# A two-layer decoder on one core: layer 0's experts of chunk c + 2 between the parts of the chain to the next sequences, and GpSimd sums the products of v and k

## The chip, the cores and the metric

The kernel runs on one core of a Trainium2 chip. The metric is the device time of one execution in microseconds (us); lower is better. TensorE (PE) multiplies matrices, VectorE (DVE) and GpSimd (POOL) work elementwise and reduce, ScalarE (ACT) evaluates functions, SyncE (SP) starts transfers. Each engine runs its own list of instructions strictly in order; semaphores order the engines against each other.

## What is computed

x has 4 batches of 512 tokens with 128 features. Six blocks are added to it in turn, each behind a layer norm: in layer 0 causal self-attention, attention with a context, and a mixture of 8 experts (width 512, top 2 of a softmax); in layer 1 a recurrence, attention with 77 context rows, and a mixture of 8 experts with a shared one. What matters here is layer 0's mixture and layer 1's recurrence:

```python
# layer 0, mixture of experts
probs = softmax(x @ router_w + router_b);  top_v, top_i = top_k(probs, 2)
h = gelu(einsum('btd,edf->ebtf', x, w1));  y = einsum('ebtf,efd->ebtd', h, w2)
out = einsum('bte,ebtd->btd', gates[..., :E], y) + gates[..., E:] * x
# layer 1, recurrence: r, w, k, v, a, b, g are projections of x and of the token before
def step(S, (r, w, k, v, a, b)):          # S: 8 x 8 for each of 16 heads and 4 batches
    Sa = einsum('bhvk,bhk->bhv', S, a)
    S = S * exp(w)[:, :, None, :] + Sa[..., None] * b[:, :, None, :] + v[..., None] * k[:, :, None, :]
    return S, einsum('bhvk,bhk->bhv', S, r)
```

## The kernel before, in words

After layer 0's two attentions (to about 640 us) tokens are handled in 4 chunks of 128 (NT = 4), all 4 batches at once, so a chunk is 512 columns.

**Layer 0's experts.** pe_route0 transposes the normed chunk (part 0) and computes the router's logits (part 1). pe_up0 makes an expert's hidden layer in four matmuls of 512 columns into two banks in turn, from the third on each waits for ScalarE's Gelu of the one two before (act_gelu0, which also issues the loads of weights two experts ahead). pe_down0 makes the output in 32 short matmul steps, one instruction pair for each. dve_add0 adds it to x_sb with the gate, in four instructions (L844). The up part of expert e + 2 follows the down part of expert e.

**The recurrence.** The state of a chunk runs in quads: four tokens are folded into one step. pool_fold, pe_fold, dve_fold and act_fold (j = 2, 3, 4) prepare that folding for a chunk from its seven projections; before them come the norm (dve_norm_stats, pool_norm, dve_norm_apply), the mixes (dve_rec_mix), the projections, the sums of squares and their inverse roots (dve_rec_norms, dve_rec_inverse), spread over heads and multiplied in (dve_rec_units). SyncE then writes the results to DRAM and reads them back with one partition for each head and half of v (sp_rec): the sequences of the chunk. In this text this is the chain to the next sequences.

A quad of dve_steps is four VectorE instructions, each waiting for the one before: state times a and w (L1135), a reduce (L1138), times b (L1141), and a reduce over nine terms into the new state (L1145): the decayed state, four products with b, and four products of v and k. GpSimd makes the latter for a block of four quads (16 tokens) at once, one block ahead (pool_inputs, L1113), in two buffers. It also makes the products with r for the block before (pool_products, L1161 to L1176), which VectorE reduces to the output after the third quad of each block (L1188, dve_outputs).

**The order.** It is written out by hand, per engine. VectorE's list for chunk c is a row of dve_steps(dve, c, t0, t1) with other work between them: experts 4 to 7 of chunk c + 1 up to token 32; then the norm of chunk c + 1 and its chain, up to the last fold at token 92; the router of chunk c + 2 beside the folds, and its experts 0 to 3 from token 96 on. The output of chunk c - 1 (dve_out1_...) also stands in the list. TensorE's and ScalarE's lists have the same sequence: 4 experts, output, the whole chain, 4 experts. GpSimd's loop has one turn for each block: products of the last block, inputs of the next, then what belongs to k, the number of the block in its chunk (norm of chunk c + 1 at k == 2, norm of c + 2 at k == 3, folds at k == 4 and 5).

Of the kernel before, what the change touches and what calls it, by code (L numbers as in the profile page):

```python
# [13 lines left out]
ALU = mybir.AluOpType  # L14
# [27 lines left out]
def decoder(nc, io, out):  # L42
    with ExitStack() as ctx:
# [244 lines left out]
        NORMS = "f0 f1 r0 r1 f2 r2 f3 r3 z0 z1 z2 m0 z3 m1 m2 m3".split()  # L288
# [569 lines left out]
        def act_gelu0(act, c, e):  # L858
# [6 lines left out]
            for n in range(NF):  # L865
# [6 lines left out]
                    "pr rp yw wp dot tmp upd rdot cd vk prod sum outer step oprod osum oscr oT mean cen osq var sd oinv ospread on gn gated bias wo res", at=norm_turn("r"))  # L872
# [12 lines left out]
        def pe_rec_turn(pe, c):  # L885
            pe.wait_ge(f.shift, max(2, c + 1))
            if c:
                pe.wait_ge(r.unit, 2 * c)
            pe_norm(pe, c, r)

        def pe_rec(pe, c):
            for n in range(7):
# [9 lines left out]
                pe.matmul(ring[n % 3], w1a[:, n, :], xi[:, n % 3, :], start=True, stop=True).then_inc(r.proj, 1)  # L902
            for k in range(2):
# [3 lines left out]
            m.then_inc(r.n2, 1)  # L907
            pe.wait_ge(r.inv, c + 1)
# [38 lines left out]
        def act_rec(act, c):  # L947
# [15 lines left out]
            act.activation(gate_T[:, c % 2, :], ring[G_ % 3], ACT.Sigmoid).then_inc(r.kept, 1)  # L963
            act.wait_ge(r.n2f, c + 1)
# [140 lines left out]
        def pool_inputs(pool, blk):  # L1105
# [3 lines left out]
            if blk >= 2:  # L1109

                pool.wait_ge(r.step, (blk - 1) * QB)
            wide = [P, QB, Q, I, DH]
            pool.tensor_tensor(terms[:, buf, :, 2 * Q + 1:3 * Q + 1, :, :],  # L1113
                               v_of(blk).rearrange("p i (q j) -> p q j i", j=Q).unsqueeze(4).to_broadcast(wide),
                               seq_of(blk, K_).rearrange("p k (q j) -> p q j k", j=Q).unsqueeze(3).to_broadcast(wide), ALU.mult).then_inc(r.vk, 1)

        def dve_steps(dve, c, t0, t1):

            for n in range((c * P + t0) // Q, (c * P + t1) // Q):
# [25 lines left out]
                dve.tensor_reduce(hist[:, buf, q, :, :], terms[:, buf, q, Q:3 * Q + 1, :, :].rearrange("p x i k -> p i k x"), AX.X,  # L1145
# [1045 lines left out]
        def _(pe):  # L2191
# [19 lines left out]
            pe_rec(pe, 0)  # L2211
            for e in (1, 2, 3):
                pe_fold(pe, 0, e + 1)
                pe_down0(pe, 1, e)
                pe_up0(pe, 1, e + 2)
            for c in range(NT):


                if c + 1 < NT:
                    for e in range(4, E0):  # L2220
                        pe_down0(pe, c + 1, e)
                        if e + 2 < E0:
                            pe_up0(pe, c + 1, e + 2)
                if c in (1, 2):
                    for part in ("mean", "var", "spread", "wo"):
                        pe_out1(pe, c - 1, part)
                if c + 1 < NT:
                    pe_rec_turn(pe, c + 1)
                    if c == 2:
                        pe_ctx1(pe)  # L2230
                    pe_rec(pe, c + 1)
                    pe_fold(pe, c + 1, 2)
                    if c + 2 < NT:
                        pe_route0(pe, c + 2, 0)
                    pe_fold(pe, c + 1, 3)
                    if c + 2 < NT:
                        pe_route0(pe, c + 2, 1)
                        pe_up0(pe, c + 2, 0)
                    pe_fold(pe, c + 1, 4)
                if c + 2 < NT:  # L2240
                    pe_up0(pe, c + 2, 1)
                    for e in range(4):
                        pe_down0(pe, c + 2, e)
                        pe_up0(pe, c + 2, e + 2)
# [481 lines left out]
```

## Time and profile before

| | us |
|---|---|
| median of 3 runs | 1512.78 |
| lowest and highest | 1500.32, 1517.42 |
| the profiled execution | 1510.49 |
| its span | 1508.7 |
| TensorE busy, share | 1267.3, 84% |
| VectorE busy, share | 958.9, 64% |
| ScalarE busy, share | 651.5, 43% |
| GpSimd busy, share | 425.8, 28% |

Busy shares are means over stages of different kinds. The recurrence runs from 768 to 1317 us; chunk 0 ends at 882, chunk 1 at 1012, chunk 2 at 1163. Chunk 3 runs beside layer 1's attention.

### The profile page before, as it was taken

What the parts mean: (1) busy time and instruction counts of PE and PEld (TensorE: products, weight loads), DVE (VectorE), ACT (ScalarE), POOL (GpSimd) and SP (SyncE); (2) the same over time, 40 slices, a digit from 0 to 9 for tenths busy, and PEclk for the clock granted to TensorE, in tenths of its full rate; (3) what the DMA queues carried; (4) which work ended last, traced back from release to release, by engine and by line L of the source; (5) the groups of instructions that cost most, each with busy time, mean ns of one, the idle gap of its engine ahead of it and who ended that gap; (6) DMA issues with size and microseconds to landing.
All of it is one profiled execution on the core that took longest, in us unless ns stands there. A gap on an engine that the chain in (4) does not pass through costs nothing.

```text
span 1508.7 us, 24116 instructions
## 1 busy us (share of the span) xinstructions
PE 1267.3 (84%) x8732; PEld 714.5 (47%) x8732; DVE 958.9 (64%) x2471; ACT 651.5 (43%) x1330; POOL 425.8 (28%) x711
## 2 busy tenths in 40 slices
PE   4999999999999999798954796696736798768877
PEld 2344444444444443575642474365416686645421
DVE  6566666666665660214269789788865777746665
ACT  0355565565665655234212332141214444625655
POOL 2132332000000000100436644744563212312434
PEclk8799999999999999699977896698755656665865
DMA  3000000000000001121430440161032200020111
GB/s 103 16 3 16 17 19 2 17 2 18 2 17 2 2 2 57 46 70 49 107 72 7 108 126 7 36 156 50 7 81 39 70 1 8 1 78 1 65 64 70
DMA packets 55893, 60.86 MB, mean 40 GB/s; under 512 B 6448, under 2 KB 41296, under 8 KB 54592
## 3 DMA queue, kind: packets, MB, share of 16 engines
q1 hardware_dynamic: 47464, 44.24, 11.3%
q10 hardware_dynamic: 8312, 15.09, 3.4%
q8 instruction: 70, 1.15, 0.3%
q14 instruction: 47, 0.39, 0.1%
HBM read 45.22 MB, written 8.26 MB: 35 GB/s over the span
## 4 chain that ended last, share of the span: by engine, by line
PE 31%; DVE 11%; POOL 6%; issue 5%; ACT 5%; SPq 1%; DMA 1%; ACTq 0%; POOLq 0%; DVEq 0%
PE st_bank L785 6%; PE st_bank L775 3%; PE pv_bank L775 3%; ACT p L1562 2%; PE st_bank L1458 2%; PE st_bank L1439 1%; DVE terms L1141 1%; DVE terms L1135 1%; DVE hist L1145 1%; PE mix_bank L1458 1%; PE st_bank L1787 1%; PE smax_bank L902 1%; POOL xi L1044 1%; PE st_bank L1472 1%; DVE sums L1138 1%
## 5 line engine op out<-in xcount | busy, mean ns | idle before, releaser
L643 ACT ACTIVATE probs<-st_bank 128x512 f32<-128x512 f32 (+3 forms) x576 | 271.8, 524 | 205.9 <-PE st_bank L470 204.6
L470 PE MATMUL st_bank<-q_t,k_t 32*128 32x512 f32 (+4 forms) x1152 | 306.9, 569 | 0.3 <-ACT probs L643 0.2
L450 PE MATMUL smax_bank<-k_t,q_t 32*128 32x512 f32 (+3 forms) x490 | 178.8, 568 | 6.3 <-DMA k_t<-qk_f 5.6
L494 PE MATMUL pv_bank<-probs,v_aug 128*32 128x256 f32 (+5 forms) x2048 | 155.9, 377 | 2.4 <-ACT heads_T L655 1.8
L470 PEld LDWEIGHTS st_bank<-q_t,k_t 32*128 32x128 f32 (+1 forms) x1152 | 104.8, 179 | 97.8 <-ACT probs L643 47.8
L450 PE MATMUL mix_bank<-k_t,q_t 32*128 32x512 f32 (+3 forms) x270 | 140.2, 600 | 0.2 <-DVE turn_a L567 0.2
L785 PEld LDWEIGHTS st_bank<-down,hidden 128*128 128x128 f32 x1024 | 123.3, 198 | 23.6 <-DVE x_sb L844 11.7
L450 PE MATMUL st_bank<-k_t,q_t 32*128 32x512 f32 (+3 forms) x264 | 133.9, 588 | 0.0
L785 PE MATMUL st_bank<-down,hidden 128*128 128x128 f32 x1024 | 123.6, 281 | 10.6 <-DVE x_sb L844 10.6
L668 POOL TENSOR_SCALAR sdev<-meanvar 128x4 f32<-128x4 f32 x24 | 7.3, 305 | 384.0 <-DVE meanvar L545 384.0
L585 DVE TENSOR_REDUCE mx<-smax_bank 128x1 f32<-128x512 f32 x127 | 84.1, 685 | 40.1 <-PE smax_bank L450 20.7
L494 PEld LDWEIGHTS pv_bank<-probs,v_aug 128*32 128x32 f32 (+1 forms) x2048 | 40.9, 108 | 143.8 <-ACT probs L643 63.4
L693 POOL TENSOR_SCALAR_AFFINE_SELECT probs<-probs 128x256 f32<-128x256 f32 x128 | 52.6, 411 | 151.6 <-ACT probs L643 151.6
L868 ACT ACTIVATE hidden<-st_bank 128x512 f32<-128x512 f32 x64 | 38.2, 597 | 114.5 <-PE st_bank L775 114.4
L1145 DVE TENSOR_REDUCE hist<-terms 128x32 f32<-128x288 f32 x128 | 83.1, 649 | 4.4
L1161 POOL TENSOR_TENSOR o_prod<-hist,seqs 128x96 f32<-128x96 f32 x31 | 14.0, 452 | 252.7 <-DVE hist L1145 252.7
L844 DVE SCALAR_TENSOR_TENSOR x_sb<-st_bank,gates,x_sb 128x128 f32<-128x128 f32 x128 | 35.9, 343 | 72.6 <-PE st_bank L785 72.6
L775 PE MATMUL st_bank<-x_T,up 128*128 128x512 f32 x128 | 75.0, 670 | 6.1 <-ACT hidden L868 6.0
L775 PE MATMUL pv_bank<-x_T,up 128*128 128x512 f32 x128 | 69.6, 627 | 0.0
L1141 DVE TENSOR_TENSOR terms<-sums,seqs 128x128 f32<-128x128 f32 x128 | 65.6, 512 | 4.4
L1562 ACT ACTIVATE p<-p,neg 128x77 f32<-128x77 f32 x192 | 49.1, 346 | 44.3 <-DVE neg L1524 44.3
L582 DVE CUSTOM_DVE_ANT_0 junk<-smax_bank,later 128x128 bf16<-128x128 f32 (+3 forms) x118 | 50.6, 451 | 25.6 <-PE mix_bank L450 12.8
(386 smaller groups left out, 2701.4 us busy)
## 6 DMA issues: line engine op xcount, KB each, us to landing
w_all<-scr_w SPq DMA_DIRECT2D x8, 1024.0 KB, 6.1
up<-in_up ACTq DMA_DIRECT2D x28, 256.0 KB, 2.9
down<-in_down ACTq DMA_DIRECT2D x28, 256.0 KB, 3.2
seqs<-scr_seq SPq DMA_DIRECT2D x24, 256.0 KB, 7.2
scr_seq<-dense SPq DMA_DIRECT2D x16, 256.0 KB, 2.4
seq_aw<-scr_aw SPq DMA_DIRECT2D x8, 320.0 KB, 9.1
q_t<-qk_f SPq DMA_DIRECT2D x32, 64.0 KB, 2.1
scr_aw<-sq SPq DMA_DIRECT2D x4, 320.0 KB, 3.0
```

What stands on the lines that cost most here:

```text
L450: m = pe.matmul(to[:, 0:w], q_t[at, g, qt * P:(qt + 1) * P], k_t[at, g, 0:w], start=True, stop=True)
L470: pe.matmul(score_banks[u % 3][0:kn, 0:T - q0], k_t[at, g, k0:k0 + kn], q_t[at, g, q0:T], start=True, stop=True).then_inc(a.st, 1)
L494: m = pe.matmul(pv_bank[32 * j:32 * j + 32, q0 + at:q0 + at + w], v_aug[0:kn, kt, 4 * g + j, :], probs[0:kn, (2 * v + j // 2) % NPR, j % 2 ...
L582: dve.tensor_tensor_reduce(junk[:, (2 * p + k) % 4, 0:w], src[:, 0:w], later[:, T - w:T], 1.0, -3e38, ALU.add, ALU.max, mx[:, G % 2, qt, j ...
L585: dve.tensor_reduce(mx[:, G % 2, qt, j:j + 1], src, AX.X, ALU.max).then_inc(a.mx_done, 1)
L643: act.activation(probs[0:kn, q % NPR, k, 0:T - q0], score_banks[u % 3][0:kn, 0:T - q0], ACT.Exp).then_inc(a.ex, 1)
L693: pool.affine_select(tri, tri, [[0, 2], [1, P]], ALU.is_ge, zero, base=0, channel_multiplier=-1).then_inc(a.cut, 1)
L775: pe.matmul(up_bank[k % 2], up0[:, g % WS, n * P:(n + 1) * P], x0_T[:, :], start=True, stop=True).then_inc(f.up, 1)
L785: m = pe.matmul(y_bank[g % 2][:, b * P:(b + 1) * P], hidden[:, g % 2, n, b * P:(b + 1) * P], down0[:, g % WS, n, :], start=(n == 0), stop= ...
L1141: dve.tensor_tensor(terms[:, buf, q, Q + 1:2 * Q + 1, :, :], sums[:, buf, q, :, :].unsqueeze(3).to_broadcast(wide), seq_of(blk, B_)[:, :, ...
L1145: dve.tensor_reduce(hist[:, buf, q, :, :], terms[:, buf, q, Q:3 * Q + 1, :, :].rearrange("p x i k -> p i k x"), AX.X, ALU.add).then_inc(r. ...
L1562: act.activation(p1[:, b % 2, h, :], p1[:, b % 2, h, :], ACT.Exp, bias=neg1[:, b % 2, h:h + 1]).then_inc(z.ex, 1)
```

## The change

Two things. First, after its product GpSimd adds the four products of a quad in two steps (512 elements, then an add of 256, then one of 128), in a new buffer vk, and writes one term instead of four, so L1145 sums 6 terms instead of 9. Second, the lists of all engines are rearranged. Experts 4 and 5 of chunk 1 come before the first quad. In each chunk c < 2 the norm and the router of chunk c + 2 come first, experts 6 and 7 of chunk c + 1 stand beside them, and experts 0 to 5 of chunk c + 2 stand between the parts of the chain of chunk c + 1: output, mixes, sums of squares, spread and folds. On TensorE pe_rec falls into three parts for this, on ScalarE the square root becomes act_rec_root. The norm that starts the chain moves from token 32 to 16.

```diff
-        terms = sr("terms", [P, 2, QB, 3 * Q + 1, DH // 2, DH])
+        vk = sr("vk", [P, QB, Q, DH // 2, DH])
+        terms = sr("terms", [P, 2, QB, 2 * Q + 2, DH // 2, DH])
...
+            wide = [P, HB, I, DH]
+            if blk:
+                pool.wait_ge(r.vk, blk)
+            pool.tensor_tensor(vk[:, :, :, :, :].rearrange("p q j i k -> p (q j) i k"), v_of(blk).rearrange("p i t -> p t i").unsqueeze(3).to_broadcast(wide),
+                               seq_of(blk, K_).rearrange("p k t -> p t k").unsqueeze(2).to_broadcast(wide), ALU.mult).then_inc(r.vkp, 1)
+            pool.wait_ge(r.vkp, 2 * blk + 1)
+            pool.tensor_tensor(vk[:, :, 0:2, :, :], vk[:, :, 0:2, :, :], vk[:, :, 2:4, :, :], ALU.add).then_inc(r.vkp, 1)
+            pool.wait_ge(r.vkp, 2 * blk + 2)
+            pool.tensor_tensor(terms[:, buf, :, 2 * Q + 1, :, :], vk[:, :, 0, :, :], vk[:, :, 1, :, :], ALU.add).then_inc(r.vk, 1)
...
-                dve.tensor_reduce(hist[:, buf, q, :, :], terms[:, buf, q, Q:3 * Q + 1, :, :].rearrange("p x i k -> p i k x"), AX.X,
+                dve.tensor_reduce(hist[:, buf, q, :, :], terms[:, buf, q, Q:2 * Q + 2, :, :].rearrange("p x i k -> p i k x"), AX.X,
```

TensorE's list for one chunk after the change (all lines added; `before` is c > 0, `second` is c + 2 < NT; the conditions are left out):

```diff
+                    pe_route0(pe, c + 2, 0)
+                pe_down0(pe, c + 1, 6)
+                    pe_route0(pe, c + 2, 1)
+                    pe_up0(pe, c + 2, 0)
+                pe_down0(pe, c + 1, 7)
+                    pe_up0(pe, c + 2, 1)
+                    pe_out1(pe, c - 1, "mean")
+                    pe_down0(pe, c + 2, 0)
+                    pe_out1(pe, c - 1, "var")
+                    pe_up0(pe, c + 2, 2)
+                pe_rec_turn(pe, c + 1)
+                    pe_out1(pe, c - 1, "spread")
+                    pe_down0(pe, c + 2, 1)
+                    pe_out1(pe, c - 1, "wo")
+                    pe_up0(pe, c + 2, 3)
+                    pe_ctx1(pe)
+                pe_rec_proj(pe, c + 1)
+                    pe_down0(pe, c + 2, 2)
+                    pe_up0(pe, c + 2, 4)
+                pe_rec_sums(pe, c + 1)
+                    pe_down0(pe, c + 2, 3)
+                    pe_up0(pe, c + 2, 5)
+                pe_rec_spread(pe, c + 1)
+                pe_fold(pe, c + 1, 2)
+                    pe_down0(pe, c + 2, 4)
+                    pe_up0(pe, c + 2, 6)
+                pe_fold(pe, c + 1, 3)
+                    pe_down0(pe, c + 2, 5)
+                    pe_up0(pe, c + 2, 7)
+                pe_fold(pe, c + 1, 4)
```

VectorE's list for one chunk after the change, cut to its core (the numbers are tokens):

```diff
+                    dve_norm_stats(dve, c + 2, f, chunk(c + 2))
+                dve_steps(dve, c, 0, 4)
+                    dve_norm0(dve, c + 2)
+                dve_steps(dve, c, 4, 8)
                 dve_add0(dve, c + 1, 6)
+                dve_steps(dve, c, 8, 12)
+                    dve_route0_logits(dve, c + 2)
+                dve_steps(dve, c, 12, 16)
                 dve_add0(dve, c + 1, 7)
...
                 dve_norm_stats(dve, c + 1, r, chunk(c + 1))
+                    dve_route0(dve, c + 2)
+                dve_steps(dve, c, 16, 20)
+                    dve_skip0(dve, c + 2)
+                dve_steps(dve, c, 20, 24)
+                dve_norm_apply(dve, c + 1, r, chunk(c + 1))
...
+                    dve_add0(dve, c + 2, 0)
...
+                    dve_add0(dve, c + 2, 1)
                 dve_steps(dve, c, 36, 40)
+                dve_rec_mix(dve, c + 1, range(4))
+                dve_steps(dve, c, 40, 44)
...
+                dve_rec_mix(dve, c + 1, range(4, 7))
...
                 dve_steps(dve, c, 48, 52)
+                    dve_add0(dve, c + 2, 2)
+                dve_rec_norms(dve, c + 1)
                 dve_steps(dve, c, 52, 56)
+                dve_rec_inverse(dve, c + 1)
                 dve_steps(dve, c, 56, 60)
+                    dve_add0(dve, c + 2, 3)
                 dve_rec_units(dve, c + 1)
+                dve_steps(dve, c, 60, 68)
                 dve_fold(dve, c + 1, 2)
+                dve_steps(dve, c, 68, 72)
+                    dve_add0(dve, c + 2, 4)
+                dve_steps(dve, c, 72, 80)
                 dve_fold(dve, c + 1, 3)
+                dve_steps(dve, c, 80, 84)
+                    dve_add0(dve, c + 2, 5)
+                dve_steps(dve, c, 84, 88)
                 dve_fold(dve, c + 1, 4)
+                    dve_steps(dve, c, 88, P)
```

ScalarE's list follows: both parts of act_route0(c + 2) at the head of the chunk, then act_gelu0 of experts 0 to 7 of chunk c + 2 between the output's square and root, the turn, act_rec, act_rec_root and the folds. On GpSimd the norm of chunk c + 2 moves to k == 0, the norm of chunk c + 1 and pool_rec_before to k == 1, fold 2 to k == 3, folds 3 and 4 to k == 4, pool_clear1 (chunk 2 alone) stays at k == 2; pool_norm(1, z) moves from k == 7 to 6. In chunk 2 the masked scores of layer 1 (dve_masked1) stand one quad earlier.

## Rows read from the trace of the kernel before

**Rows 1.** windows: us, busy (instructions) by engine, clock, DMA, GB/s

```profile
740.00:768.00 28.00, 23.02 (x124) 15.55 (x124) 2.12 (x6) 7.95 (x14) 1.32 (x1) 0.97 0.92 192
...
768.00:882.00 114.00, 70.94 (x303) 45.90 (x304) 100.65 (x236) 27.02 (x42) 66.63 (x111) 0.78 0.26 62
...
882.00:1012.00 130.00, 101.68 (x456) 67.46 (x456) 108.92 (x248) 36.58 (x57) 68.74 (x121) 0.80 0.29 70
...
1012.00:1163.00 151.00, 92.05 (x433) 63.11 (x433) 110.36 (x237) 33.53 (x76) 75.02 (x127) 0.68 0.21 48
```

**Rows 2.** VectorE's waits, chunk 0, then chunk 1: two of each

```profile
DVE esum L807 <- ACT expd L856: 4.2, 1, 4.2
...
DVE x_sb L844 <- PE st_bank L785: 0.2, 1, 0.2
...
DVE x_sb L844 <- PE st_bank L785: 5.5, 4, 1.4
...
DVE x_sb L1257 <- PE st_bank L1232: 0.4, 1, 0.4
```

**Rows 3.** groups by shape, VectorE, 768 to 1163: busy us, mean ns

```profile
L1145 DVE TENSOR_REDUCE hist<-terms 128x32 f32<-128x288 f32 x96 | 62.4, 650 | 3.3
...
L1141 DVE TENSOR_TENSOR terms<-sums,seqs 128x128 f32<-128x128 f32 x96 | 52.7, 549 | 3.3
...
L1135 DVE TENSOR_TENSOR terms<-hist,seq_aw 128x160 f32<-128x160 f32 x95 | 51.2, 539 | 1.4
...
L1138 DVE TENSOR_REDUCE sums<-terms 128x16 f32<-128x128 f32 x96 | 27.5, 286 | 3.3
...
L1188 DVE TENSOR_REDUCE o_seq<-o_prod 128x64 f32<-128x896 f32 x23 | 24.8, 1078 | 0.3 <-POOL o_prod L1176 0.3
...
L844 DVE SCALAR_TENSOR_TENSOR x_sb<-st_bank,gates,x_sb 128x128 f32<-128x128 f32 x80 | 22.4, 343 | 10.7 <-PE st_bank L785 10.7
```

**Rows 4.** groups by shape, GpSimd, 768 to 1163

```profile
L1113 POOL TENSOR_TENSOR terms<-seq_v,seqs 128x512 f32<-128x512 f32 x25 | 38.0, 1522 | 28.6 <-DMA seq_cd<-scr_cd 28.6
...
L1168 POOL TENSOR_TENSOR o_prod<-hist,seqs 128x128 f32<-128x128 f32 x23 | 12.3, 535 | 0.0
```

**Rows 5.** the tile terms: ns least, median, most

```profile
L1141 DVE TENSOR_TENSOR terms<-sums,seqs x128: 372/380/1481, 770.2 to 1316.1; 128x128 f32<-128x128 f32 x128
```

**Rows 6.** timeline of VectorE (start, us, instruction): first masked score

```profile
1142.06 0.48 DVE L1515 TENSOR_TENSOR p<-st_bank,mask1c 128x308 f32<-128x308 f32 x1 [12.25 <-PE st_bank L1439]
```

**Rows 7.** timeline of TensorE, two down parts, an up part between

```profile
887.27 3.73 PE L785 MATMUL st_bank<-down,hidden 128*128 128x128 f32 x32
...
894.37 3.73 PE L785 MATMUL st_bank<-down,hidden 128*128 128x128 f32 x32
```

**Rows 8.** timeline of GpSimd: fold's end, a block's products, inputs

```profile
848.43 1.14 POOL L1054 TENSOR_TENSOR sq<-dense 128x128 f32<-128x128 f32 x1
...
882.65 0.44 POOL L1161 TENSOR_TENSOR o_prod<-hist,seqs 128x96 f32<-128x96 f32 x1 [5.30 <-DVE hist L1145]
...
886.68 1.46 POOL L1113 TENSOR_TENSOR terms<-seq_v,seqs 128x512 f32<-128x512 f32 x1
```

**Rows 9.** timeline of ScalarE: Gelu table and first Gelu

```profile
853.46 1.28 ACT L868 ACT_TABLE_LOAD   x1
...
854.75 0.60 ACT L868 ACTIVATE hidden<-st_bank 128x512 f32<-128x512 f32 x1
```

**Rows 10.** timeline of TensorE: sums of squares; output matmuls' first, last

```profile
813.86 1.95 PE L906 MATMUL mix_bank<-sq,pick_in 128*128 128x128 f32 x16
...
1053.45 0.79 PE L1231 MATMUL st_bank<-bo1a,one_row 1*128 1x128 f32 x2 [5.83 <-DVE o_n L1251]
...
1058.51 0.80 PE L1232 MATMUL st_bank<-w1a,o_n 128*128 128x128 f32 x2
```

**Rows 11.** SyncE's last load of sequences; tile seq_cd, issue to landing

```profile
865.63 0.92 SPq L1007 DMA_DIRECT2D seq_cd<-scr_cd  x1
...
DMA to landing us min/median/max: 6.3/8.5/10.7
```

More of the change, by code:

```diff
@@ L2210, in _ @@
             pe_up0(pe, 1, 2)
-            pe_rec(pe, 0)
-            for e in (1, 2, 3):
-                pe_fold(pe, 0, e + 1)
+            pe_rec_proj(pe, 0)
+            pe_rec_sums(pe, 0)
+            pe_rec_spread(pe, 0)
+            for e in range(1, 6):
+                if e < 4:
+                    pe_fold(pe, 0, e + 1)
                 pe_down0(pe, 1, e)
                 pe_up0(pe, 1, e + 2)
[L2216 to L2240, printed above, removed]
-                    pe_up0(pe, c + 2, 1)
-                    for e in range(4):
-                        pe_down0(pe, c + 2, e)
-                        pe_up0(pe, c + 2, e + 2)
@@ L2321, in _ @@
             dve_rec_units(dve, 0)
-            for e in (1, 2, 3):
-                dve_fold(dve, 0, e + 1)
+            for e in range(1, 6):
+                if e < 4:
+                    dve_fold(dve, 0, e + 1)
                 dve_add0(dve, 1, e)
@@ L2341, in _ @@
+                dve_steps(dve, c, 28, 32)
+                if before:
+                    dve_out1_inverse(dve, c - 1)
                 dve_steps(dve, c, 32, 36)
                 if before:
-                    dve_out1_inverse(dve, c - 1)
+                    dve_out1_norm(dve, c - 1)
+                if second:
+                    dve_add0(dve, c + 2, 1)
                 dve_steps(dve, c, 36, 40)
-                if before:
-                    dve_out1_norm(dve, c - 1)
-                dve_norm_apply(dve, c + 1, r, chunk(c + 1))
@@ L2348, in _ @@
-                dve_steps(dve, c, 40, 48)
+                dve_rec_mix(dve, c + 1, range(4))
+                dve_steps(dve, c, 40, 44)
                 if before:
                     dve_out1_residual(dve, c - 1)
+                dve_rec_mix(dve, c + 1, range(4, 7))
+                dve_steps(dve, c, 44, 48)
+                if not second:
+                    dve_norm_stats(dve, 0, z, chunk(0))
+                    dve_ctx1(dve)
                 dve_steps(dve, c, 48, 52)
-                dve_rec_mix(dve, c + 1, range(4))
@@ L2353, in _ @@
                 if second:
-                    dve_norm_stats(dve, c + 2, f, chunk(c + 2))
-                else:
-                    dve_norm_stats(dve, 0, z, chunk(0))
+                    dve_add0(dve, c + 2, 2)
+                dve_rec_norms(dve, c + 1)
                 dve_steps(dve, c, 52, 56)
-                dve_rec_mix(dve, c + 1, range(4, 7))
+                dve_rec_inverse(dve, c + 1)
                 dve_steps(dve, c, 56, 60)
-                if not second:
-                    dve_ctx1(dve)
```

167 lines of the change are left out of this document (88 added, 79 removed).

## The prediction, on record before the change was run

> **What bounds the kernel now.** I read the table of windows first, cut where the recurrence passes from one chunk to the next. VectorE (DVE) is busy 100.7 of 114 us in chunk 0 and 108.9 of 130 in chunk 1, and only 110.4 of 151 in chunk 2 [rows 1]. TensorE is busy longer in total on the page, but here it waits for VectorE's order. So in chunks 0 and 1 the time is VectorE's work plus what its queue waits for. The waits on VectorE come next: seven in chunk 0 make 8.9 us, eight in chunk 1 make 16.8 [rows 2]. Chunk 1 holds the four 1.4 us waits for experts that run back to back; both have the router's waits (logits, then exponential). Last I read durations by shape. A quad costs 650 + 549 + 539 + 286 ns and a gap of some 0.1 us, 2.13 us in all [rows 3].
>
> **The shorter reduce.** L1145 reads 192 instead of 288 elements for each of 32 outputs. The fixed part is about 0.15 us (128 and 896 contiguous elements take 286 and 1078 ns, so 1.03 ns an element and 0.15 us over); then 288 elements cost 1.73 ns each, and 96 fewer save 0.166 us [rows 3]. The ends are 1.03 ns an element (0.100 us) and a duration in proportion (0.216 us). I take 0.166, since the read keeps its stride.
>
> **GpSimd's two adds.** The product stays at 1.5 us. An add of 256 elements lies between 128 at 0.535 and 512 at 1.52, so 0.86 us, and no more than the 1.52 of the whole product; the second is 0.54 [rows 4]. With two gaps this is 1.5 us a block (1.1 if both cost 0.54, to 2.2), 32 times. It is not free: the first quad waits for it, and VectorE's two-input operations slow down beside GpSimd. L1141 takes 372 ns at least and 1481 at most [rows 5], with a mean of 549. Taking 372 and 420 ns as undisturbed, the excess is 0.3 us a quad against 210 us of GpSimd work under 96 quads [rows 1]: 0.135 us per us. The 35 us added there cost 0.05 us a quad. A quad then falls from 2.13 to 2.0 us, which saves 3.7 us a chunk.
>
> The Trainium skill, "SBUF — State Buffer", section "SBUF: two separate sides", says that VectorE with two SBUF inputs and GpSimd take a port pair as an exclusive lock and "the other fully blocks". The row of L1141 agrees that whole operations wait. Read at its worst, each added microsecond would block one of VectorE, and the sum would grow by some 35 us instead of 5.
>
> **What moves ahead.** Experts 4 and 5 of chunk 1 go into the gap before the first quad, where VectorE is busy 2.1 of 28 us [rows 1] and waits for sequences. That is free. Chunk 2 then opens with two experts instead of four: two additions of four instructions at 0.34 us with their overlap (2.2 us) [rows 3] and about 5 us of waits for experts go, as chunk 1 has 5.5 [rows 2]. The chain to the last sequences and to the scores starts that much sooner. But the first masked score, at 1142.06, waited 12.25 us for the end of that chain [rows 6], and will wait again; one quad more is left to do behind it. Part is given back in the queue that TensorE keeps (8 output matmul pairs, then layer 1's context, then the projections), so I take -5.2 us for chunk 2.
>
> **What the new order adds.** Here each wait is the length of the queue ahead of the awaited thing, less the work that VectorE has meanwhile. An expert's down part is 3.6 us and its up part as long (7.1 us from 887.27 to 894.37 for both) [rows 7].
> 1. dve_norm0 comes after one quad. Its rstd stands on GpSimd behind the previous block's products (882.65 to 886.68, 4.0 us), the next inputs (1.46 + 1.5) [rows 8] and 1.5 us of norm: 8.5 us. Chunk 1: 6.4 us of wait. Chunk 0 has no products ahead: 2.2, plus 1.5 because the first quad itself starts later.
> 2. Expert 6's down stands on TensorE behind the transposes of xn0: 1.1 + 3.6, against one quad and half of norm0: 2.2 us.
> 3. Expert 7's down stands behind pe_up0(c+2, 0), whose third matmul needs ScalarE's first Gelu, which needs the exponential, which needs dve_route0_logits. From there: exponential 0.25 (its table loaded ahead), Gelu table 1.28, Gelu 0.60 [rows 9], two ups 1.8, down 3.6, in all 7.5 us against one quad: 5.5 us.
> 4. Chunk 1 only, the output of chunk 0 (in chunk 2 the same queue holds chunk 1's, from which the row is): after the gate there are eight matmul pairs at 0.73 (1053.45 to 1059.3) [rows 10], an up part and a projection, 10.4 us; VectorE has one addition, one quad and three mixes, 5.3: wait 5.1. With 1.7 before, at the inverse and expert 1: 6.8.
> 5. The sums of squares stand behind expert 2's down and up: 1.6 + 3.6 + 3.6 + 1.95 = 10.7 us after the last mix (the sums' 16 short matmuls begin at 813.86) [rows 10]. VectorE has two quads and an addition: 5.5.
> 6. The spread stands behind expert 3's down and up: 8.3 against 7.4 on VectorE, and its second half: 1.2.
> 7. Folds. fold(3) on GpSimd is behind a block's products and inputs (7 us), fold 3's and fold 4's matmuls on TensorE behind an expert each: 2.2 + 1.2 + 1.6 = 5.0. After fold 4 the block's products are late for o_seq: 1.6.
> 8. Sequences. GpSimd's fold ended at 849.57 (848.43 + 1.14) [rows 8]; the last of SyncE's loads is issued at 865.63 and takes 8.5 us [rows 11]. That is 25 us; with inputs (2.9) the next chunk can start 27.9 us after the fold. VectorE then has ten quads, three o_seq, the fold's end and the 1.6 left: 25.6. It waits 2.3 us at the start of chunks 1 and 2, where it did not wait before.
>
> **The sum.** Chunk 0: 1.5 + 2.2 + 2.2 + 5.5 + 5.5 + 1.2 + 5.0 + 1.6 = 24.7, less the old 8.9 and the quads' 3.7: +12.1. Chunk 1: 2.3 + 6.4 + 2.2 + 5.5 + 6.8 + 5.5 + 1.2 + 5.0 + 1.6 = 36.5, less 16.8 and 3.7: +16.0. Chunk 2: 2.3 - 5.2 = -2.9. Chunk 3 shares its time with layer 1's attention; its quads can save 3.7 or nothing, I take half: -1.9. Together +23.3 us. The profiled execution took 1510.5 us, 2.3 below the median of the three runs: 1533.8 on its scale, 1536 on the median's.
>
> **The rivals.**
> *Half the waits are absorbed.* Items 5 to 8 depend on small differences between two queues, each some 10 us long, and an earlier wait shortens a later one. If half of the 61.2 us is left, the old 25.7 and the quads stand against it: 1536 - 30.6 would be 1505; with three quarters left 1521. I take 1515. For: the same chain ran in the old order with small waits. Against: items 1 and 3 are orders in a queue, nothing can shorten them.
> *VectorE's work decides, and the kernel gets faster.* One mechanism: in chunks 0 and 1 VectorE is 84 to 88% busy, so each experts' wait only uses time that it would have spent in others. New waits equal the old 25.7, quads save 0.117 x 128 = 15.0 and chunk 2 its 5.2: 1492.6. It decides if each of the two chunks has less than the old wait in front of x_sb's additions and the norms, under some 10 us; I count 13 in items 2, 3 and 5 alone.
> *TensorE at half clock.* The granted clock is 1.00 in neither sparse chunk: 0.78 and 0.80, 0.68 in chunk 2 [rows 1]; these are mixes of 2.4 and 1.2 GHz. Experts now run between gaps. At 1.2 GHz a part takes up to 7.2 us instead of 3.6, on some six parts a chunk that VectorE waits behind; if half of these run so, 11 us a chunk: 1558. The Trainium skill ("TensorE: Matmul & The Clock Gate", Part 1) says that "the default state is throttled, and activity releases the throttle"; by it, spreading the experts costs clock, and the sum would be this rival's.
> *The reduce is not shorter*, as the stride or a fixed cost decides: 0.166 us for each of 112 quads (chunk 3 counted half) is lost: 1555.
>
> **Chances.** Forecast 0.42, half clock 0.14, no shorter reduce 0.04, absorbed 0.22, faster 0.18. A measurement of this kernel tells about 1% (15 us) from no change. The forecast and the two above it are slower by over 1%, with a little of the absorbed case: 0.61; faster 0.17; the same 0.22. The range goes from 1494, which leaves out a part of the faster case, to 1560: half clock, or the reduce's lower end (0.066 x 128 = 8 us) and GpSimd's 2.2 us (0.7 x 32 x 0.135 = 3 us) on the forecast's upper side. The signs are mixed, so the likeliest case's own range is 1522 to 1548.
>
> **What the profile after would show.** L1145 at 450 to 520 ns; GpSimd with two new groups of 32 near 0.9 and 0.55 us; VectorE's waits on GpSimd's rstd (L793) near 6 us once, on st_bank (L785) near 5 us ahead of one addition in each of chunks 0 and 1, on mix_bank (L906) over 4 us twice, and a wait of the first quad of chunk 1 or 2 for GpSimd's terms. Chunk 0 lasts 126 us or more, chunk 1 over 140. Wrong would be: those waits under 2 us, so that the chunks end earlier than before; L1135 and L1141 with unchanged means would only help a little.

## The result, and the profile after

| | before | after |
|---|---|---|
| median of 4 runs each | 1511.84 us | 1541.61 us |
| lowest and highest | 1500.32, 1517.42 | 1534.05, 1545.31 |
| the profiled execution | 1510.49 | 1534.05 |
| its span | 1508.7 | 1532.3 |

The ratio after to before is 1.020, with an interval of 1.013 to 1.027. The forecast was 1536. The profiled execution after is the lowest of its four, so its span grew by 23.6 us where the medians grew by 29.8.

The table of windows of the kernel after, cut at the ends of the chunks (from 2 us ahead of the end of the first quad). Columns: window, length, busy us (and instructions) of TensorE, its weight loads, VectorE, ScalarE and GpSimd, granted clock, DMA share, GB/s.

```profile
771.50:900.30 128.80, 85.50 (x406) 56.64 (x406) 96.10 (x232) 35.35 (x55) 74.80 (x126) 0.84 0.28 67
900.30:1049.00 148.70, 99.93 (x504) 71.02 (x504) 103.22 (x247) 38.80 (x59) 78.29 (x137) 0.86 0.23 54
1049.00:1196.60 147.60, 74.92 (x304) 49.85 (x308) 107.79 (x228) 28.68 (x68) 86.03 (x143) 0.57 0.20 45
1196.60:1343.90 147.30, 126.24 (x922) 105.20 (x918) 110.08 (x243) 78.08 (x222) 51.55 (x111) 0.63 0.07 20
```

VectorE has less to do than before and takes longer for it. The same cut of the kernel before, for its first two chunks (a finer cut than [rows 1]):

```profile
769.20:882.60 113.40, 71.54 (x308) 46.50 (x309) 100.19 (x236) 27.02 (x42) 65.43 (x110) 0.79 0.26 62
882.60:1012.20 129.60, 101.28 (x453) 67.06 (x452) 108.56 (x247) 36.58 (x57) 68.74 (x121) 0.80 0.29 70
```

VectorE's work falls by 4.1 and 5.3 us, and the chunks grow by 15.4 and 19.1. What grew is waiting. The table of VectorE's waits in the first two chunks after, chunk 0 first (total us, times, longest us; the first quad's wait of 8.4 for GpSimd's terms belongs to the gap and is left out):

```profile
DVE x_sb L845 <- PE st_bank L786: 13.5, 5, 6.9
...
DVE nrm L935 <- PE mix_bank L909: 5.4, 1, 5.4
DVE dense L946 <- PE mix_bank L917: 3.0, 1, 3.0
DVE xi L1086 <- PE smax_bank L1069: 3.0, 2, 2.4
DVE xn L794 <- POOL rstd L671: 2.0, 1, 2.0
```

```profile
DVE x_sb L845 <- PE st_bank L786: 16.4, 5, 7.1
DVE nrm L935 <- PE mix_bank L909: 5.4, 1, 5.4
DVE xn L794 <- POOL rstd L671: 5.0, 1, 5.0
DVE o_inv L1254 <- ACT o_sd L1278: 4.2, 1, 4.2
DVE xi L929 <- PE smax_bank L903: 3.5, 2, 2.9
DVE dense L946 <- PE mix_bank L917: 3.1, 1, 3.1
```

All rows of the two tables make 28.2 and 40.8 us, where the kernel before had 8.9 and 16.8 [rows 2]. So the waits grew by 43.3 us and the work fell by 9.4. In chunks 2 and 3 the time fell by 3.8 and 6.2 us. The groups by shape, 769 to 1196 us, to be read against [rows 3] and [rows 4]:

```profile
L1153 DVE TENSOR_TENSOR terms<-sums,seqs 128x128 f32<-128x128 f32 x96 | 55.6, 579 | 3.3
L1147 DVE TENSOR_TENSOR terms<-hist,seq_aw 128x160 f32<-128x160 f32 x95 | 53.6, 564 | 2.1
L1157 DVE TENSOR_REDUCE hist<-terms 128x32 f32<-128x192 f32 x95 | 46.1, 485 | 3.3
```

```profile
L1122 POOL TENSOR_TENSOR vk<-seq_v,seqs 128x512 f32<-128x512 f32 x25 | 37.1, 1483 | 32.5 <-DMA seq_cd<-scr_cd 32.4
...
L1125 POOL TENSOR_TENSOR vk<-vk 128x256 f32<-128x256 f32 x25 | 19.9, 795 | 2.0
...
L1127 POOL TENSOR_TENSOR terms<-vk 128x128 f32<-128x128 f32 x25 | 12.3, 491 | 2.0
```

The reduce went from 650 to 485 ns; the two products of a quad went up by 30 and 25 ns. A quad is 0.11 us shorter.

### The profile page after: what moved, and what is told of

Its sections match the earlier page's. It is cut to its first block, busy times and chain, and to the rows that moved or that the text cites. A ratio compares the mean times of both kernels' runs of the same rounds, so it can differ in the third digit from the quotient of the medians.

```text
span 1532.3 us, 24176 instructions
## 1 busy us (share of the span) xinstructions
PE 1251.6 (82%) x8724; PEld 711.0 (46%) x8732; DVE 945.1 (62%) x2471; ACT 654.5 (43%) x1333; POOL 464.8 (30%) x775
## 4 chain that ended last, share of the span: by engine, by line
PE 26%; DVE 14%; POOL 7%; ACT 5%; issue 3%; DMA 2%; SPq 2%; ACTq 0%; another core or an unknown queue 0%; POOLq 0%; DVEq 0%
PE st_bank L786 5%; PE st_bank L776 2%; DVE terms L1147 2%; DVE terms L1153 2%; PE pv_bank L776 2%; ACT p L1574 2%; DVE hist L1157 1%; PE st_bank L1470 1%; DVE o_seq L1200 1%; PE st_bank L1451 1%; DVE sums L1150 1%; PE mix_bank L1470 1%; PE st_bank L1799 1%; PE smax_bank L903 1%; POOL o_prod L1177 1%
## 5 line engine op out<-in xcount | busy, mean ns | idle before, releaser
L786 PEld LDWEIGHTS st_bank<-down,hidden 128*128 128x128 f32 x1024 | 129.2, 206 | 10.0 <-issue 9.2
L786 PE MATMUL st_bank<-down,hidden 128*128 128x128 f32 x1024 | 129.4, 289 | 0.0
L776 PE MATMUL st_bank<-x_T,up 128*128 128x512 f32 x128 | 72.1, 646 | 10.5 <-ACT hidden L869 10.4
L1153 DVE TENSOR_TENSOR terms<-sums,seqs 128x128 f32<-128x128 f32 x128 | 69.6, 544 | 4.4
L1147 DVE TENSOR_TENSOR terms<-hist,seq_aw 128x160 f32<-128x160 f32 x127 | 68.1, 536 | 2.6
L1574 ACT ACTIVATE p<-p,neg 128x77 f32<-128x77 f32 x192 | 49.1, 346 | 43.3 <-DVE neg L1536 43.3
```

What stands on the lines that cost most here:

```text
L776: pe.matmul(up_bank[k % 2], up0[:, g % WS, n * P:(n + 1) * P], x0_T[:, :], start=True, stop=True).then_inc(f.up, 1)
L786: m = pe.matmul(y_bank[g % 2][:, b * P:(b + 1) * P], hidden[:, g % 2, n, b * P:(b + 1) * P], down0[:, g % WS, n, :], start=(n == 0), stop= ...
L1147: dve.tensor_tensor(terms[:, buf, q, 0:Q + 1, :, :], prev.unsqueeze(1).to_broadcast(wide), by.unsqueeze(2).to_broadcast(wide), ALU.mult).t ...
L1153: dve.tensor_tensor(terms[:, buf, q, Q + 1:2 * Q + 1, :, :], sums[:, buf, q, :, :].unsqueeze(3).to_broadcast(wide), seq_of(blk, B_)[:, :, ...
L1574: act.activation(p1[:, b % 2, h, :], p1[:, b % 2, h, :], ACT.Exp, bias=neg1[:, b % 2, h:h + 1]).then_inc(z.ex, 1)
```

## The experiments

"Ratio" is to the kernel before on the same chip, with its interval. "Chunks" are the four lengths from the first quad's end to the ends of the chunks, in the profiled execution: 111.3, 129.7, 151.4, 153.6 before (sum 545.9) and 126.8, 148.7, 147.6, 147.4 after (570.4).

**1. The sum on GpSimd alone.** The order of before, with GpSimd's product and two adds of the change, the terms tile cut to match, and this:

```diff
-                dve.tensor_reduce(hist[:, buf, q, :, :], terms[:, buf, q, Q:3 * Q + 1, :, :].rearrange("p x i k -> p i k x"), AX.X,
+                dve.tensor_reduce(hist[:, buf, q, :, :], terms[:, buf, q, Q:2 * Q + 2, :, :].rearrange("p x i k -> p i k x"), AX.X,
```

> The old order with the new sum on GpSimd alone. Queue theory (the loss is all in the order): VectorE's quads get cheaper as they did in the changed kernel (hist 649 to 482 ns, the two products 25 to 30 ns longer), about 0.1 us net for each of 128 quads, minus 2 us for the later first quad: 8 to 12 us faster than before, ratio 0.992 to 0.995. Rival, GpSimd's work takes it back: VectorE's waits for the port or for o_prod grow, no change or slower, ratio 1.000 to 1.005.

Measured: 1511.26 us, 12 runs, ratio 1.0005 (0.9972 to 1.0039); chunks 113.0, 128.2, 151.4, 151.5. No gain: the interval reaches to 4 us faster, and the sum of the prediction counted 9.3 for it (3.7 in each of chunks 0 and 1, 1.9 in chunk 3). Its first two chunks in the table of windows:

```profile
777.20:892.20 115.00, 73.49 (x310) 48.38 (x311) 97.82 (x235) 27.12 (x42) 75.98 (x126) 0.75 0.26 61
892.20:1020.40 128.20, 99.41 (x447) 65.03 (x447) 103.02 (x247) 36.56 (x57) 81.45 (x137) 0.81 0.29 71
```

VectorE's work fell by 2.4 and 5.5 us, and its waits rose from 8.9 to 12.9 and from 16.8 to 21.0: 7.9 less work, 8.2 more waiting.

**2. The order alone.** The changed kernel with the old product of four terms and the old reduce.

> The new order with the old product and reduce. Queue theory: the whole loss and the quads' gain missing, 1541.6 plus about 10: ratio 1.023 to 1.03 to the kernel before, chunks 0 and 1 some 4 us longer each than in the changed kernel. Rival, the sum on GpSimd is part of the loss (it delays rstd and the inputs, which items 1 and 8 of the prediction wait for): ratio 1.01 to 1.018.

Measured: 1540.36 us, 4 runs, ratio 1.0205 (1.0151 to 1.0258); chunks 124.6, 148.9, 147.4, 148.7. The order is the whole loss. Its windows:

```profile
776.00:902.60 126.60, 83.95 (x406) 55.71 (x406) 100.25 (x233) 35.38 (x55) 63.13 (x110) 0.86 0.28 68
902.60:1051.60 149.00, 102.45 (x504) 72.12 (x504) 107.44 (x248) 38.82 (x59) 68.02 (x121) 0.84 0.23 54
```

Its waits are 21.7 and 36.9 us. With the sum, the kernel after works 8.4 us less in these two chunks and waits 10.4 more, in the same places: 2.0 and 5.0 for rstd where the order alone has none and 3.6, since the two adds (0.80 + 0.49 us) stand ahead of GpSimd's norm; in chunk 0 3.0 at the fold (L1086) where it has 0.2.

**3. Expert 7's down part first.**

```diff
                     pe_route0(pe, c + 2, 1)
+                pe_down0(pe, c + 1, 7)
+                if second:
                     pe_up0(pe, c + 2, 0)
-                pe_down0(pe, c + 1, 7)
-                if second:
```

> The changed kernel with expert 7's down part ahead of pe_up0(c + 2, 0) on TensorE. Queue theory: the waits of 6.9 and 7.1 us ahead of expert 7's addition fall to 1 to 3 us, and the later experts come some 1 to 2 us later: 6 to 10 us faster than the changed kernel, ratio to before 1.013 to 1.017. Rival, the waits are filled by others further on (VectorE's later waits grow by as much): ratio as the changed kernel's, 1.020.

Measured: 1527.87 us, 4 runs, ratio 1.0132 (1.0073 to 1.019); chunks 121.9, 143.1, 148.7, 147.9, in sum 8.9 us less than after. The waits at expert 7's addition fell from 6.9 and 7.1 to 1.5 and 0.5. Item 3 of the prediction is shown, by the wait and the chunks; the interval of the ratio still overlaps the change's.

**4. The chain ahead of the experts.** The sums of squares ahead of expert 2 and the spread ahead of expert 3 on TensorE, with expert 3's addition one quad later.

```diff
+                pe_rec_sums(pe, c + 1)
                 if second:
                     pe_down0(pe, c + 2, 2)
                     pe_up0(pe, c + 2, 4)
-                pe_rec_sums(pe, c + 1)
+                pe_rec_spread(pe, c + 1)
                 if second:
                     pe_down0(pe, c + 2, 3)
                     pe_up0(pe, c + 2, 5)
-                pe_rec_spread(pe, c + 1)
```

> The changed kernel with the sums of squares and the spread each ahead of the expert that stood before it on TensorE, and expert 3's addition one quad after the units. Queue theory: the wait for the sums (5.4 us twice) and for the spread (3.0 us twice) go, perhaps 1 to 2 us come back at the additions of experts 2 and 3: 10 to 14 us faster than the changed kernel, ratio 1.011 to 1.014. Rival, absorbed later (folds and experts 4 and 5 wait for TensorE instead): less than 5 us, ratio 1.017 or more.

Measured: 1532.93 us, 4 runs, ratio 1.0175 (1.0121 to 1.0229); chunks 126.2, 147.3, 146.2, 147.7, in sum 2.9 less. The 5.4 us in front of nrm went, and two others came, in chunk 0:

```profile
DVE x_sb L845 <- PE st_bank L786: 16.6, 4, 6.9
DVE nrm L939 <- ACT nrm_sd L972: 4.0, 1, 4.0
```

The root stands on ScalarE behind the Gelu of expert 4. The move on one engine gave the wait to the next engine's queue.

**5. TensorE kept at work ahead of expert 6.** The changed kernel with matmuls whose result nobody reads (5 in chunk 0, 7 in chunk 1, released by the sequences' landing or the last step).

```diff
...
+                    for _ in range(7 if c else 5):
+                        pe.matmul(ring[0], blk_mean[:, :], w1a[:, 0:4, :].rearrange("p n d -> p (n d)"), start=True, stop=True)
                     pe_route0(pe, c + 2, 0)
```

> Changed kernel with matmuls that nobody reads (5 of 128x512 in front of expert 6 of chunk 2, issued once the sequences of chunk 1 have landed, and 7 in front of expert 6 of chunk 3, once the last step of chunk 1 is done), so that TensorE is not idle for 12 and 32 us ahead of expert 6's transposes. Theory (the down part of expert 6 takes 5.6 to 5.7 us because its clock has fallen, and VectorE waits 4.5 us at its addition): its matmuls take under 4.2 us again, the wait falls from 4.5 to about 2.5 us twice, that at expert 7's addition from 6.9 and 7.1 by about 1 each: 3 to 7 us less than the changed kernel, 1535 to 1539. Rival (the added matmuls delay expert 6, or VectorE finds the next wait): the same time within 2 us, or up to 3 us more.

Measured: 1536.24 us, 4 runs, ratio 1.0171 (1.0108 to 1.0235), not to be told from the change's; chunks 124.4, 148.3, 147.4, 144.9. But the down part changed as expected. TensorE's timeline and windows of the kernel after, where it had been idle 12.1 us ahead of the transposes:

```profile
775.98 1.15 PE L758 MATMUL mix_bank<-ident,xn 128*128 128x128 f32 x4 [12.11 <-DVE xn L794]
776.93 5.63 PE L786 MATMUL st_bank<-down,hidden 128*128 128x128 f32 x32
```

```profile
776.00:783.00 7.00, 7.00 (x40) 6.70 (x40) 2.43 (x9) 1.88 (x2) 0.00 (x0) 0.65 0.01 2
```

and with the added matmuls:

```profile
776.40 3.74 PE L786 MATMUL st_bank<-down,hidden 128*128 128x128 f32 x32
```

```profile
776.00:780.00 4.00, 4.00 (x35) 3.83 (x34) 1.69 (x5) 1.88 (x2) 0.00 (x0) 1.00 0.01 4
```

The granted clock was 0.65, a mix of 1.2 and 2.4 GHz, and then 1.00; the same 32 steps took 5.63 and 3.74 us. The waits at expert 6 fell from 4.5 twice to 2.5 twice. In chunk 0 the time followed (2.4 us less); in chunk 1 the wait at expert 7 grew from 7.1 to 8.6.

**6. The root moved too.** Experiment 4, and:

```diff
                 act_rec(act, c + 1)
+                act_rec_root(act, c + 1)
                 if second:
                     act_gelu0(act, c + 2, 4)
-                act_rec_root(act, c + 1)
```

> e4_chain_first with one more move: on ScalarE the root of the output's norm stands ahead of the Gelu of expert 4, which it stood behind. Theory (the 4.0 us at the output's norm in that run are ScalarE's queue): the two waits of 4.0 go, x_sb and the fold behind them take back half: 3 to 5 us less than that run, about 1529 (6 to 8 less than the changed kernel on the same chip doubled: about 12). Rival (what comes from TensorE is late anyway, and the wait only changes its name): the same as e4_chain_first, ratio to before 1.0175 within 0.002.

Measured: 1533.38 us, 4 runs, ratio 1.0164 (1.0093 to 1.0235); chunks 122.3, 145.7, 148.8, 148.3, in sum 2.4 less than in 4. The two waits of 4.0 us are gone. By the medians alone this is the rival's result; by the chunks it lies just under the theory's 3 to 5 us: chunks 0 and 1 lost 3.9 and 1.6, and chunk 2, where the edit changes nothing, grew by 2.6. In this profiled execution and in that of 5 the code behind the recurrence took 195 us, where all others have 187 to 192; 75 to 100 us behind the recurrence's end the granted clock is 0.63 in both and 0.93 in the kernel after. So their spans don't show what their chunks gained. With both moves 5.3 us of the 16.9 at items 5 and 6 came back.

**7. GpSimd's norm first.**

```diff
+                if k == 0 and c + 2 < NT:
+                    pool_norm(pool, c + 2, f)
                 if blk:
                     pool_products(pool, blk - 1)
                 if blk + 1 < NT * NB:
                     pool_inputs(pool, blk + 1)
-                if k == 0 and c + 2 < NT:
-                    pool_norm(pool, c + 2, f)
```

> Changed kernel, but GpSimd normalizes the tokens of chunk c + 2 ahead of block 0's products and not behind them. Theory (the waits at expert 6's inputs of 1.96 and 5.04 us are GpSimd's queue): they fall to under 1 us, and the time by 3 to 6 us, to 1536 to 1539. Rival (the first block's products come 1 to 2 us later and the first quad waits for them instead): the same time within 2 us.

Measured: 1530.79 us, 4 runs, ratio 1.0126 (1.0063 to 1.0189); chunks 125.4, 144.7, 147.7, 147.6, in sum 5.1 less. The waits of 2.0 and 5.0 for rstd are gone; expert 6's are 3.7 and 4.7. Item 1 is shown in the same way.

**8. The old order with its own queue mended.** The kernel before; on ScalarE the logits' exponential ahead of expert 0's Gelu, on VectorE the logits one quad later.

```diff
+                        act_route0(act, c + 2, 1)
                         act_gelu0(act, c + 2, 0)
                     act_fold(act, c + 1, 4)
                 if c + 2 < NT:
-                    act_route0(act, c + 2, 1)
...
-                if second:
-                    dve_route0_logits(dve, c + 2)
                 dve_fold(dve, c + 1, 3)
-                dve_steps(dve, c, 84, 92)
+                dve_steps(dve, c, 84, 88)
+                if second:
+                    dve_route0_logits(dve, c + 2)
+                dve_steps(dve, c, 88, 92)
```

> The kernel before, in its order, with two moves: on ScalarE the exponentials of the routing's logits stand ahead of expert 0's first Gelu, and on VectorE the logits are read one quad later, behind the third fold. Theory (in the old order too, the waits between the chunks are queues standing behind one another: 2.5 and 4.3 us at the logits, 4.2 and 4.5 us behind the exponentials): half to all of these 15 us go, 1497 to 1503 us, ratio 0.990 to 0.995. Rival (the wait moves on to the next product of TensorE, as it did with the sum on GpSimd): the same time, ratio 0.998 to 1.002.

Measured: 1508.57 us, 12 runs, ratio 0.997 (0.9932 to 1.0008); chunks 105.5, 123.8, 150.6, 152.1. In the profile 14.1 us of chunks are gone, and the waits at logits and exponential, 15.5 us in chunks 0 and 1, are no longer among VectorE's. But the theory holds only in part. In their place VectorE waits 4.8 and 5.0 us at a fold, as the rival had it; this is its row of chunk 0:

```profile
DVE xi L1079 <- PE smax_bank L1062: 4.8, 1, 4.8
```

All its waits in these two chunks fell by 4.7 us, from 25.7 to 21.0. The other 7.1 of the 11.8 us that the chunks lost are VectorE's own work. The same products took less time: on average L1141 605 and 593 ns in chunks 0 and 1 before, 500 and 535 here, and L1135 515 and 575, then 495 and 530. No run tells whether this comes with the order or belongs to this execution.

The median moved by 3 only. The profiled execution's first quad ended at 786.9, 15.6 us later than before, behind code that is the same. Half of this arose in one stretch of the attention:

```profile
460.00:480.00 20.00, 20.00 (x124) 10.33 (x120) 7.61 (x14) 6.60 (x13) 0.00 (x0) 0.61 0.00 1
```

TensorE is busy throughout and its granted clock is 0.61; the kernel before has 1.00 there. TensorE's matmuls were 3.5 us later than the same ones before when the stretch began and 11.0 when it ended. Of the rest, 2.2 us arose in the first 60 us, 1.3 near 380, where the clock is 0.96 from 360 to 400 for 1.00 before, and 3.9 from 680 to 720. Over all profiles of this study the first quad ended between 771.2 and 786.9.

**9. The same with the sum on GpSimd.**

> e8_old_exp_early with the products of v and k summed by GpSimd, as the change has it. Theory (the 0.094 us per quad that the sum saved in the old order turned into waits at the logits and the exponentials, and those are gone now): 3 to 8 us less than e8_old_exp_early, ratio to before 0.990 to 0.995. Rival (the quads that got shorter stand beside experts that TensorE paces, so VectorE waits for it by as much): the same as e8_old_exp_early, ratio 0.996 to 0.999.

Measured: 1502.59 us, 12 runs, ratio 0.9948 (0.9917 to 0.9978); chunks 105.8, 122.6, 150.1, 152.4. It is faster than both kernels, 0.5% faster than the kernel before. What the sum adds to 8 isn't settled: 0.0022 between two ratios whose intervals are 0.003 wide to each side, 1.0 us in the chunks. In the first two, VectorE's work fell from 96.0 and 105.6 to 93.9 and 102.1 us and its waits rose from 7.1 and 13.9 to 9.7 and 16.3. The trade of experiments 1 and 2 again.

**10. The new order mended in three places:** the edits of 3, 6 and 7 together.

> The changed kernel with the three edits together: expert 7's down part ahead of expert 0's up part of the next chunk, the sums, the root and the spread of the chain to the sequences ahead of experts 2, 3 and 4, and GpSimd's normalization ahead of block 0's products. Theory (the loss is a sum of VectorE's waits at single places, each of which goes with its cause): the four chunks take 8.9 + 5.2 + 5.1 us less than with the change, about 551 of 570 us, the time 1520 to 1525, ratio 1.006 to 1.010. Rival (the waits pass on to the next product of TensorE): two thirds of it at most, 1526 to 1530, ratio 1.010 to 1.013.

Measured: 1514.53 us, 10 runs, ratio 1.0041 (1.0009 to 1.0073); chunks 115.3, 133.3, 148.5, 147.7, in sum 25.6 less than after, where the theory had 19.2; the median, too, lies below what theory and rival had. The gains of the three add up, and in chunk 1 more came (the inverse waited 2.5 instead of 4.2).

**11. And the output's root.** Experiment 10, and on ScalarE:

```diff
+                if before:
+                    act_out1(act, c - 1, "root")
                 if second:
                     act_gelu0(act, c + 2, 2)
-                if before:
-                    act_out1(act, c - 1, "root")
```

> e10_new_mended, and on ScalarE the root of layer 1's output norm stands ahead of the Gelu of expert 2 of the next chunk, which it stood behind. Theory (the 4.2 us at the inverse of that norm in chunk 1 are ScalarE's queue, that waits for expert 2's up part): the wait falls under 1 us and the chunk is 2 to 4 us shorter than in e10_new_mended. Rival (the wait of 2.4 us at expert 1's addition behind it grows by as much): the same time, chunk 1 within 1 us.

Measured: 1509.14 us, 10 runs, ratio 0.9998 (0.9967 to 1.003); chunks 119.1, 129.2, 149.7, 143.3. Chunk 1 is 4.1 us shorter and the wait at the inverse is gone, which was 2.5 us in 10. Another 1.7 us of waits went at expert 7, whose down part took 3.82 us here and 5.37 in 10, and the edit doesn't touch that. Chunk 0, which the edit doesn't touch, is 3.7 longer: expert 6's and 7's down parts took 6.33 and 5.45 us in this execution, 4.88 and 3.82 in that of 10. Chunk 3, not touched either, is 4.4 shorter. With all four edits the new order's loss is gone: the ratio is 1.000 within 0.003.

**12. And the matmuls of 5.**

> e11_new_mended_out with the matmuls that nobody reads of e5_warm, so that TensorE has work ahead of expert 6 of chunks 2 and 3. Theory (in that run the waits of 5.2 and 3.2 us at experts 6 and 7 in chunk 0, 4.3 and 0.6 in chunk 1, are down parts of 6.3 and 5.5 us on TensorE's lower clock): the down parts take 3.7 us, the four waits of 13.3 us fall to 6 or 7, and the first two chunks together are 4 to 7 us shorter: ratio 0.996 to 0.998. Rival (the sums of expert 7 stand behind the same queue and only the name of the wait changes): less than 2 us, ratio 0.999 to 1.001.

Measured: 1510.81 us, 12 runs, ratio 0.9992 (0.9952 to 1.0033); chunks 115.5, 131.5, 149.7, 147.7. The down parts took 3.74 and 3.82 us in chunk 0, which is 3.6 us shorter than in 11. Chunk 1 is 2.3 longer, because the added matmuls start with the last step of chunk 0 and ran slowly themselves:

```profile
892.81 9.00 PE L2242 MATMUL smax_bank<-w1a,blk_mean 128*128 128x512 f32 x14 [23.86 <-DVE hist L1157]
901.64 0.60 PE L758 MATMUL mix_bank<-ident,xn 128*128 128x128 f32 x4
902.08 3.74 PE L786 MATMUL st_bank<-down,hidden 128*128 128x128 f32 x32
```

They kept the transposes waiting to 901.64, and expert 6's wait rose to 7.1 us. In experiment 5 they took 7.68 us and were done 0.83 us before the norm of chunk 3 came; the edit of 7 brings it sooner, and here they stood in front of the transposes. The rival's result, though not by the rival's mechanism.

## Why the prediction was right, and where it was not

**The time and the mechanism held, and luck had a part in how well.** The sum was 23.3 us and the span grew by 23.6, the medians by 29.8. By chunk, predicted and measured (the lengths that stand ahead of the experiments): +12.1 and +15.5; +16.0 and +19.0; -2.9 and -3.8; -1.9 and -6.2. It was waits of VectorE's queue in chunks 0 and 1, as argued; 61.2 us of them were forecast, 69.0 came. The sum was 6.4 us too low in chunks 0 and 1 and 5.2 too high in chunks 2 and 3; that these two cancel is luck. (The 8.9 us before were six waits, not seven.)

| item | predicted, chunk 0 / 1 | measured |
|---|---|---|
| 1 norm, rstd on GpSimd | 3.7 / 6.4 | 2.0 / 5.0 |
| 2 expert 6's down | 2.2 / 2.2 | 4.5 / 4.6 |
| 3 expert 7 behind expert 0's up | 5.5 / 5.5 | 6.9 / 7.1 |
| 4 output chain | - / 6.8 | - / 11.6 |
| 5 sums of squares | 5.5 / 5.5 | 5.4 / 5.4 |
| 6 spread | 1.2 / 1.2 | 3.0 / 3.1 |
| 7 folds and o_seq | 6.6 / 6.6 | 4.1 / 1.6 |
| 8 sequences late | - / 2.3 | - / 0.0 |

**Items 1, 3 and 5 were read from the code as pure order,** and are the best. Experiments 7 and 3 took the waits of items 1 and 3 away one by one, and 5.1 of 7.0 and 8.9 of 12.0 us came back. Item 5's wait was removed as well, but with item 6's only 5.3 of 16.9 us came back: behind it stood ScalarE's queue, then experts and folds on TensorE.

**Item 2 failed by the clock.** I took a down part at 3.6 us; behind an idle stretch of 12.1 and 32.0 us it took 5.6 and 5.7. Experiment 5 shows that this is the clock and 2.0 us of each wait. The rival of half clock had the number of parts and not the size. It took three of six parts in each chunk to run on the low clock, for 3.6 us more each. Three parts in each took over 4 us (5.6, 4.7 and 4.3 in chunk 0; 5.7, 5.1 and 5.4 in chunk 1), 3.5 and 5.0 us more in all than at 3.7 each. Yet the mean granted clock of chunks 0 and 1 rose, from 0.79 and 0.80 to 0.84 and 0.86. The Trainium skill ("TensorE: Matmul & The Clock Gate", Part 1) says that activity releases the throttle. The trace agrees with that at expert 6 behind its idle stretch, twice; my reading, that spreading the experts costs clock all over, was wrong. Why the mean rose is not shown: TensorE's busy share rose from 0.63 to 0.66 in chunk 0 and fell from 0.78 to 0.67 in chunk 1. In chunk 2, which has two experts less, it fell from 0.68 [rows 1] to 0.57.

**Item 4 failed by a queue that I had not followed.** I had 1.7 us at the inverse and expert 1, and it was 6.6. ScalarE's timeline after shows why:

```profile
946.72 0.60 ACT L869 ACTIVATE hidden<-st_bank 128x512 f32<-128x512 f32 x1 [0.36 <-PE st_bank L776]
947.58 0.60 ACT L869 ACTIVATE hidden<-pv_bank 128x512 f32<-128x512 f32 x1 [0.26 <-PE pv_bank L776]
948.20 1.28 ACT L1278 ACT_TABLE_LOAD   x1
949.49 0.37 ACT L1278 ACTIVATE o_sd<-smax_bank,gn_eps 128x128 f32<-128x128 f32 x1
```

The variance was ready at 943.2 us (TensorE's matmuls started at 941.19 and took 1.97); the root stood behind four Gelu operations of expert 2 that wait for its up part on TensorE. Experiment 11 took it away, and chunk 1 lost 4.1 us, of which 1.7 can be TensorE's clock at expert 7.

**Items 7 and 8 were too high.** The sequences of chunk 1 were never late; the waits ahead of them, which held VectorE up, are the likely reason. Each wait of a queue lowers the later ones, as the absorbed rival said. It came true for these two items, not for half of the sum.

**The failed term is the quads' credit.** "Saves 3.7 us a chunk" is right as work (VectorE's busy time fell by 4.1 and 5.3) and wrong as time. It is nil in the old order (experiment 1), about nil in the new (2 against the change), 1 us of chunks in the mended old one (9 against 8). Each time the waits rose by as much as the work fell: 8.2 for 7.9, 10.4 for 8.4, 5.0 for 5.6. My own formula said so: a wait is the queue ahead less VectorE's work meanwhile, and shorter quads are less work meanwhile. I used the quads' new length in none of the items and took the credit on top. Without the credit the forecast for the order alone is 1545; its ratio of 1.0205 puts it at 1544 on the same scale, and its waits were 58.6 us where 61.2 were forecast. The change then should have come 9 us lower and did not. The items erred to both sides: 2, 3, 4 and 6 were too low by 16.2 us for both chunks, 1, 7 and 8 too high by 12.9, and 4.7 us of waits, most of them at the additions of later experts, stood in no item. Chunk 3 gained 4.9 us by the order alone, where I had nothing; no run here shows why.

**The port.** I had 0.05 us a quad for GpSimd's added work, and the two products grew by 0.055 us. That this agrees is luck: with the order alone, without the added work, they take as long (experiment 2: 593 and 553 ns, after 564 and 579, before 539 and 549):

```profile
L1141 DVE TENSOR_TENSOR terms<-hist,seq_aw 128x160 f32<-128x160 f32 x95 | 56.3, 593 | 2.1
L1147 DVE TENSOR_TENSOR terms<-sums,seqs 128x128 f32<-128x128 f32 x96 | 53.1, 553 | 3.3
```

In the old order the sum made them 0.07 us longer (experiment 1), for 0.33 us more of GpSimd's work a quad:

```profile
L1141 DVE TENSOR_TENSOR terms<-hist,seq_aw 128x160 f32<-128x160 f32 x95 | 56.9, 599 | 1.4
L1147 DVE TENSOR_TENSOR terms<-sums,seqs 128x128 f32<-128x128 f32 x96 | 53.6, 559 | 3.3
```

By the rule of the Trainium skill ("SBUF — State Buffer", "SBUF: two separate sides") that the other engine "fully blocks", all 0.33 could have shown; the traces have a fifth of it in the old order and nothing in the new.

**The faster rival** held that new waits only take the place of others. They did not: once their causes were taken away, 8.9 and 5.1 us of chunks came back (experiments 3 and 7), and 25.6 with three edits (experiment 10). Its 1492.6 us was never seen in this order. Part of it is right, though: 2 us taken from a wait at expert 6 gave 0.4 in chunk 1 of experiment 5.

Open: why the profiled executions of 8 and 9 both began the recurrence 11 to 16 us late with a low clock in the attention, whose code is that of before. Two in two may be chance; if it is, the medians of 8 and 9 should still show the 14 and 15 us that their chunks lost, and they show 3 and 7. Or part of what the chunks lost, the shorter products above all, belongs to these executions too. A profile for each of several executions would settle it; it was not tried.

## What to carry to other kernels

When an engine's list waits for others' lists, shortening its work can buy nothing, for it only arrives earlier at the same wait, as three pairs of runs here show: count the saving behind the last wait only. When you move work between the links of a chain, write down for every link what stands ahead of it on each engine that it crosses, the one that does the small step (a root, a norm) above all. The losses at items 1 and 4, and what stayed of item 5, were each one short operation behind a long queue on the engine that makes it, and moves of a few neighbouring calls, on four engines, gave back the whole 2%. After a move mends one wait, look at the next engine before you judge the move.

## What was unexpected in the hardware

- TensorE's granted clock fell below 1.00 in the middle of full work: 0.61 in 460 to 480 us of experiment 8, 0.58 in experiment 9, 0.91 in experiment 1, where the kernel before has 1.00. The work of this stretch ended 7.5 us later by it in 8 and 9 each; with what arose elsewhere the recurrence started up to 15.6 us later. This may be a good part of this kernel's spread from run to run, which is 1500 to 1528 us.
- The same down part behind about 10 us of idle time took 4.88 us in one execution and 6.33 in another (experiments 10 and 11), with granted clocks of 0.59 in the latter's 774 to 781 us. The Trainium skill ("TensorE: Matmul & The Clock Gate", Part 1) calls this effect run-variable, and the two executions agree.
- Matmuls put in to hold the clock up run partly on the low clock themselves: the 7 of experiment 12 (14 instructions of 512 columns in the trace) took 9.00 us, at a granted clock of 0.69. Where the work behind them is ready before they end, they cost more than they give.
